# Counting tiny entries only in the first pass of a two-network graph kernel

**Profiler page.** The page is one execution under the profiler, slowest core; times in us unless marked ns, Lnnn a source line. Parts: engine busy times, 40 slices in busy tenths (PEclk is TensorE's granted clock), DMA queues, the critical chain, the costliest instruction groups (busy, mean ns, idle before and its releaser), DMA issues.

```text
span 994.1 us, 11330 instructions
## 1 busy us (share of the span) xinstructions
PE 931.9 (94%) x3457; PEld 629.1 (63%) x3457; DVE 725.9 (73%) x859; ACT 564.5 (57%) x626; POOL 289.9 (29%) x356
## 2 busy tenths in 40 slices
PE   7899999999997888899999589999999999999995
PEld 2355555555554664566666467777878787878783
DVE  3579888888886643777776786797679875987760
ACT  4675585585574442666665346943595349543432
POOL 1125225225314122666665730120112011201011
PEclk9899999999998999999999799999999999999998
DMA  9997777776702549799999999989777987798600
GB/s 310 364 379 227 248 244 226 240 252 216 222 0 85 183 166 346 225 367 364 357 361 211 211 199 215 201 180 215 146 160 159 217 175 142 159 209 168 141 12 15
DMA packets 233065, 211.66 MB, mean 213 GB/s; under 512 B 7384, under 2 KB 171244, under 8 KB 233020
## 3 DMA queue, kind: packets, MB, share of 16 engines
q1 hardware_dynamic: 224048, 205.55, 78.5%
q10 hardware_dynamic: 8492, 4.21, 1.6%
q0 software_dynamic: 480, 1.38, 0.4%
HBM read 206.91 MB, written 4.19 MB: 212 GB/s over the span
## 4 chain that ended last, share of the span: by engine, by line
PE 45%; issue 18%; POOL 17%; DVE 7%; ACT 4%; SPq 4%; DMA 3%; POOLq 0%; ACTq 0%; DVEq 0%
PE ps L1334 11%; PE ps L1329 11%; PE ps L1328 11%; PE ps L1358 4%; DVE ml L1209 3%; POOL ln L720 3%; POOL ln L723 3%; POOL t L745 3%; POOL ln L725 2%; DMA ring<-in_adj_dram 2%; PE ps L632 2%; SPq L456 2%; POOL ln L721 2%; PE ps L1365 1%; PE ps L1268 1%
## 5 line engine op out<-in xcount | busy, mean ns | idle before, releaser
L632 PE MATMUL ps<-ring,xs 128*128 128x512 f32 x512 | 233.0, 606 | 10.8 <-DMA ring<-in_adj_dram 10.8
L1431 ACT ACTIVATE mh<-ring 128x2048 fp32r<-128x2048 f32 x64 | 122.8, 1918 | 145.0 <-PE ps L1334 129.3
L1531 DVE STREAM_TRANSPOSE ring<-ring 128x2048 f32<-128x2048 f32 x64 | 147.7, 2307 | 46.7 <-ACT ring L1440 35.7
L1538 DVE TENSOR_TENSOR ml<-ring,mh 128x2048 fp32r<-128x2048 f32 x64 | 147.5, 2305 | 40.6 <-ACT mh L1431 40.6
L632 PEld LDWEIGHTS ps<-ring,xs 128*128 128x128 f32 x512 | 96.8, 194 | 122.9 <-issue 103.6
L1209 DVE TENSOR_TENSOR ml<-ring,mh 128x1024 fp32r<-128x1024 f32 x96 | 121.2, 1308 | 57.6 <-ACT mh L1064 56.8
L720 POOL TENSOR_TENSOR ln<-mv,lnc 128x4 f32<-128x4 f32 x32 | 32.1, 1003 | 404.4 <-DVE mv L769 404.4
L887 DVE TENSOR_TENSOR acc<-acc,ring 128x2048 f32<-128x2048 f32 x48 | 135.5, 2823 | 17.2 <-DMA ring<-in_adj_dram 12.9
L1064 ACT ACTIVATE mh<-ring 128x1024 fp32r<-128x1024 f32 x96 | 98.7, 1057 | 37.8 <-PE ps L1259 26.6
L1328 PE MATMUL ps<-mh,x1h 128*128 128x512 f32 x256 | 109.9, 429 | 5.8 <-DVE x1l L1412 5.8
L1328 PE MATMUL ps<-mh,vh 128*128 128x512 f32 x256 | 101.4, 396 | 4.8 <-ACT mh L1431 4.8
(11 more groups left out here) (170 smaller groups left out, 1366.1 us busy)
## 6 DMA issues: line engine op xcount, KB each, us to landing
ring<-in_adj_dram SPq DMA_DIRECT2D x119, 1024.0 KB, 6.2
ring<-in_adj_dram SPq DMA_DIRECT2D x260, 256.0 KB, 5.3
xp<-in_x_dram SPq DMA_DIRECT2D x16, 256.0 KB, 7.3
xs<-in_x_dram SPq DMA_DIRECT2D x8, 256.0 KB, 9.0
x_rows<-z ACTq DMA_DIRECT2D x8, 256.0 KB, 6.2
self<-in_L_gnn_x_dram SPq DMA_DIRECT2D x16, 128.0 KB, 3.7
ring<-x_rows SPq DMA_DIRECT2D x8, 256.0 KB, 6.3
xp<-x_rows SPq DMA_DIRECT2D x8, 256.0 KB, 6.6
```

Of the source, the lines that this page charges most:

```text
L632: last = pe.matmul(ps[:, par, :], xs[:, k, :], ring[:, q, b * PANEL:(b + 1) * PANEL], start=(k == 0), stop=(every_edge and k == CHUNKS - 1 ...
L1431: act.activation(pieces(mh, q), turned_slot(q), ACT.Copy).then_inc(hi3, 1)
L1531: dve.transpose(turned_slot(q).rearrange("p (t g c) -> p g t c", t=BLK, c=SQ), ring[:, q % ROW_SLOTS, :].rearrange("p (g t c) -> p g t c", ...
L1538: dve.tensor_tensor(pieces(ml, q), turned_slot(q), pieces(mh, q).bitcast(FP32), ALU.subtract).then_inc(lo3, 1)
```

**Timings so far.**

| what | before |
|---|---|
| median of 3 runs | 995.02 us (994.47 to 997.28) |
| profiled execution | 996.03 us, span 994.1 us |
| TensorE busy | 931.9 us (94%) |
| VectorE busy | 725.9 us (73%) |
| ScalarE busy | 564.5 us (57%) |
| GpSimd busy | 289.9 us (29%) |
| fp32 products of pass 1, L632 | 233.0 us busy, x512 |
| sums of slots on VectorE, L887 | 135.5 us busy, x48 |
| counting on ScalarE in pass 1, L696 and L697 | 80.0 and 75.9 us busy, x40 each |

**Reference program.**

```python
def _layer(h, M, W_in, b_in, W_out, b_out, W_self, b_self, gamma, beta):
    A = M / (jnp.sum(M, axis=0, keepdims=True) + EPS)
    mask = A > THRESH                       # THRESH = 1e-06
    W = jnp.where(mask, A, 0.0)
    T = h @ W_in + b_in
    weighted_sum = jnp.einsum('ji,jd->id', W, T)
    weight_sum = jnp.sum(W, axis=0)
    has_edge = jnp.any(mask, axis=0)
    agg = jnp.where(has_edge[:, None], weighted_sum / (weight_sum[:, None] + EPS), T)
    out = agg @ W_out + b_out + (h @ W_self + b_self)
    ...                                     # layer norm over features
# L0: h = relu(_layer(x, adj, ...)); h = relu(_layer(h, adj, ...)); x = layernorm(x + h)
# L1: for xi in (x, x2): ax = adj @ xi; h = 2 * ax (eps = 0); three times h = relu(h @ W.T + b)
#     x = layernorm(x + concat(h1, h2) @ Wm.T + bm)
```

**Modification.** Pass 1 counts all eight slots of every panel: ScalarE slots 0, 1, 2, 4, 5 and 7 (one more than before), VectorE slots 3 and 6 by one `scalar_tensor_tensor` each, put just before it adds the slot. Pass 3 counts nothing, and its semaphores and waits for the counting are gone.

```diff
-SEEN1 = (0, 2, 4, 6, 7)
-SEEN3_ACT = (0, 1, 2, 3, 5)
-SEEN3_DVE = (4, 6, 7)
-SEEN3_PANELS = (1, 3, 5)
...
+SEEN1 = (0, 1, 2, 4, 5, 7)
+TINY1 = (3, 6)
+COUNTED = PANELS * len(SEEN1)
...
+        junk_d = sb("junk_d", [P, SLOTW], U8, where=first)
...
             # dve_pass1, slot(p, q)
+                if detect and q in TINY1:
+                    dve.wait_ge(S.slot_dve, p * SLOTS + q)
+                    dve.scalar_tensor_tensor(junk_d[:, :], ring[:, q, :], BIG, ring[:, q, :], ALU.is_lt,
+                                             ALU.logical_and,
+                                             accum_out=tiny[:, bass.ds(p * len(TINY1) + TINY1.index(q), 1)])
                 if q == 1:
...
             # act_pass3
-            def count_slot(p, q):
-
-                n = SEEN3_ACT.index(q)
-                col = p * COLS3_ACT + (n + COLS1 - COLS3_ACT)
-                act.wait_ge(seen3_act, count3(p, SEEN3_ACT, q) - STEP3)
-                act.activation(junk3(0, I8), turned_slot(q), ACT.Sign, bias=nbig[:, :],
-                               accum_out=sg[:, bass.ds(col, 1)])
-                act.activation(junk3(1, I8), turned_slot(q), ACT.Exp, scale=-2.0 ** 100,
-                               accum_out=nz[:, bass.ds(col, 1)]).then_inc(seen3_act, STEP3)
...
-                    if detect and counted3(p, par) and q in SEEN3_ACT:
-                        count_slot(p, q)
...
             # dve_pass3
-            def find_tiny(p, q):
-
-                n = SEEN3_DVE.index(q)
-                dve.wait_ge(seen3_dve, count3(p, SEEN3_DVE, q) - STEP3)
-                dve.scalar_tensor_tensor(junk3(2, U8), turned_slot(q), BIG, turned_slot(q), ALU.is_lt, ALU.logical_and,
-                                         accum_out=tiny[:, bass.ds(p * COLS3_DVE + (n - COLS3_DVE), 1)]) \
-                    .then_inc(seen3_dve, STEP3)
...
-                    if counted3(p, par) and q >= 1:
-                        turned_counted(p, q - 1)
...
-                    if detect and counted3(p, par) and q in SEEN3_DVE:
-                        find_tiny(p, q)
```

More of the change, by code:

```diff
@@ L204, in gnn_program @@
         flag_i = sb("flag_i", [P, 1], I32)
-        nz = sb("nz", [P, COLS1 + (PANELS - 2) * COLS3_ACT])
-        sg = sb("sg", [P, COLS1 + (PANELS - 2) * COLS3_ACT])
-        tiny = sb("tiny", [P, (PANELS - 2) * COLS3_DVE])
+        nz = sb("nz", [P, COUNTED])
+        sg = sb("sg", [P, COUNTED])
+        tiny = sb("tiny", [P, PANELS * len(TINY1)])
         fl = sb("fl", [P, 5])
@@ L271, in gnn_program @@
         const_ready = sem("const_ready")
-        seen3_act = sem("seen3_act")
-        seen3_dve = sem("seen3_dve")
         bad_ready = sem("bad_ready")
@@ L1181, in dve_bad @@
             dve.wait_ge(S1.slot_act, PANELS * SLOTS)
-            dve.wait_ge(seen3_act, count3(SEEN3_PANELS[-1], SEEN3_ACT, SEEN3_ACT[-1]))
-            dve.wait_ge(seen3_dve, count3(SEEN3_PANELS[-1], SEEN3_DVE, SEEN3_DVE[-1]))
             dve.scalar_tensor_tensor(sg[:, :], nz[:, :], 2.0, sg[:, :], ALU.mult, ALU.add, accum_out=fl[:, 0:1])
@@ L1305, in turned_slot @@
             return ring[:, SLOTS - 2 + q % 2, :]
[L1307 to L1318, removed]
         def pe_pass3(pe, detect):
@@ L1423, in act_pass3 @@
             act.sem_inc(stored, 16)
-            if detect:
-                act.sem_inc(seen3_act, len(SEEN3_ACT))
             copy_y, norm_a, norm_b = act_post2(act)
@@ L1508, in dve_pass3 @@
             steps = Steps(dve, dve_step3)
-            if detect:
-                dve.sem_inc(seen3_dve, len(SEEN3_DVE))
             layer, residual2 = dve_post2(dve, steps2)
[L1513 to L1518, removed]
             def turn(p, q):
@@ L1567, in panel @@
                         residual2(PANELS - 2)
-                    if counted3(p, par) and q >= 1:
-                        turned_counted(p, q - 1)
-                    if counted3(p - 1, 1 - par) and q == 0:
-                        turned_counted(p - 1, SLOTS - 1)
                     if q + 1 < SLOTS:
```

**Estimate beforehand.** The prediction took TensorE to bound the kernel in pass 1. Its terms summed as 995.0 + 6 + 2 - 1.3 = 1001.7 us; it forecast 1001.5 us, range 996.0 to 1007.5.

**Effect.** Run time stayed within half a per cent, up by 0.43%.

The changed kernel takes 1000.12 us (median of five, 999.59 to 1001.12) against 995.7 us for the one before (five runs): ratio 1.0043, 95% interval 1.0027 to 1.0058, so it is 4.4 us slower. The profiled execution took 999.59 us and has a span of 997.8 us, against 996.03 and 994.1 before.

What follows compares the result with a forecast made beforehand.

Steps and rivals of the forecast that it cites:

- The chain that it named: Pass 1: products, VectorE, GpSimd's factors, normalisation, relus, products; closes within a panel, so panels 2 to 7 lose about 6 us.
- ScalarE's order: Pass 1: slot 1's count before the relus makes TensorE's second layer 0.9 to 1.0 us late in panels 2 to 7.
- VectorE's counts just fit: Pass 1: two counts of 2.28 us per panel bring VectorE to 35.0 us, as its waits for TensorE shrink.
- one delay in panel 1: Pass 1, panel 1: a count before slot 6 delays VectorE by 2.3 us, then factors and column sums, costing 2 us once.
- Pass 3 gives back at most 1.3 us: Pass 3: TensorE idles 0.43 us in the stretch with a counted panel; three such panels give back at most 1.3 us.

**Why the prediction was right in its sum and off in two of its terms.**

The forecast was 1001.5 us, slower with a chance of 0.80; 1000.12 us was measured against 995.7 us before. The chain that it named is the largest single loss, 3.87 us between the two traces, and it is the one that was shown by an experiment. Between the traces some 9.5 us were lost and 5.9 us won. That the sum came within 1.4 us of the measured time is partly luck: terms that were off or not foreseen cancelled. Pass 1 was bound by TensorE, which was busy for all 219.16 us of six panels. ScalarE's added count of slot 1, about 4.1 us, stands in program order between the normalisation and the relus whose result TensorE's second layer needs, and the relus had only 2.2 us of room. Every panel became 0.6 us longer (the first of the six 0.95 us): six panels took 223.03 us. With that count made behind the relus and nothing else changed they took 219.25 us, and the kernel 995.12 us, which is level with the one before (ratio 0.9993, against 1.0044 for the kernel after). Of the 5 us between these two kernels, measured on two chips, the panels account for 3.8.

Term by term:

- **ScalarE's order, forecast 0.9 to 1.0 us in each of six panels, about 6 us.** Right in mechanism, too large: measured 3.87 us, 0.6 a panel. The mis-sized step took the relus to end 5.58 us behind the normalisation (200.17 to 205.75 us), with 4.1 us for the count, and added a latency on top. In the trace after they end 5.21 us behind it (204.12 to 209.33 us), since the count holds the relus up by 3.88 us only (from its start at 204.03 to theirs at 207.91 us; neighbouring activations overlap a little), and TensorE starts the layer 0.06 us later.
- **VectorE's counts just fit, but for one delay in panel 1, forecast 2 us.** Right. In steady panels VectorE works 34.4 of 37.17 us, and with its counts taken out the six panels still took 222.94 us, so VectorE is not the bound. The first factors, which wait for it, come 1.85 us later in the pair of traces, and 2.3 us on average of all. The whole kernel without these counts took 995.05 us, 5 us less than with them; the shift explains about 2.3 us of that, another 2.7 us are a shorter passage between pass 1 and pass 2, for which the counts are not shown to be the cause.
- **Pass 3 gives back at most 1.3 us.** Wrong: it gave back 4.09 us between the first and the last merge, and part of the 1.77 us ahead of it. The step that failed read TensorE's idle time of a counted panel, 0.43 us, as all that the counts cost. Two more waits stood beside it, about 0.3 us each by the lengths of the panels, and were counted as busy time, because the ends of matmuls are modelled and an instruction that starts late still covers its gap. With the counts of pass 3 alone taken out, the kernel before went from 996.82 to 993.8 us, 3.0 us. The Trainium skill, "Perfetto Trace Analysis", section "Identifying the Most-Contended Engine", calls the busy share of matmuls no good measure of how close a kernel is to TensorE's peak, since they are pipelined; of hidden waits it says nothing. This case's trace adds them: 49.57 of 50 us busy in a stretch with a counted panel, beside 1.0 us lost for each such panel.
- **Not foreseen: addresses, 1.8 us gained between the merges.** The shorter count tiles moved the tiles behind them by 128 bytes, and a slot of 24 products in pass 3 went from 5.56 to 5.53 us. With the old addresses put back in the changed kernel, first to last merge took 339.28 us, and not 337.49. These 1.8 us are part of the 4.09 us above.
- **Not foreseen: the passage from pass 1 to pass 2, 3.65 us lost.** The same instructions ran at a mean granted clock of 0.90 over 118.70 us, where it was 0.93 over 115.05 us. As the clock has two levels, 1.2 and 2.4 GHz, those means stand for 2 x 0.10 x 118.70 = 23.7 us and 2 x 0.07 x 115.05 = 16.1 us at the lower one; 7.6 us more, in which half the pace is lost, are 3.8 us (an estimate from means rounded to 0.01, each good to some 1.2 us). Before it fell, TensorE had idled for 1.63 us, waiting for a high part until 339.47 us, and then ran at full clock until about 340.8; the kernel before had the same wait of 1.63 us at that point of its work and kept the full clock after it. What decides it is not settled, nor whether the change causes it: the changed kernel with its count tiles lengthened, so that the tiles behind them lie where they did before, has the same pass 1 and took 114.68 us in its trace. The unchanged kernel before varied from 993.93 us at a mean clock of 0.981 to 1001.76 us at 0.971 over 25 executions.

So errors of opposite sign met: forecast +6, +2 and -1.3 us; measured in the traces +3.9, +1.9 and -5.9 (4.09 and 1.77), and +3.7 in the passage, for which the clock is the likely cause. Of the -1.77 us, 0.7 are the waits in the first half of the first counted panel and some 0.4 the addresses (0.28 a panel); the rest lies within what this stretch, from the sixth store of pass 2 to the first merge, varied from trace to trace, 101.5 to 103.3 us.

**What to carry to other kernels.**

On an engine that is far from full, the place of added work counts, not its sum: look in the timeline for what stands next in program order, who waits for it, and how much room it has; 4.1 us of work on an engine with 12 us idle per panel cost 0.6 us a panel, and moving it behind a 1.4 us stage (the relus) made it free. When TensorE is the bound, small waits are read from the distance between starts of like matmuls, since its busy time hides them. A difference of some microseconds between two traces should be cut at common events before it is put down to the change: here a stretch with a lower clock was 3.65 of the 9.5 us lost, and tile addresses, by estimate, 2.2 of the 5.9 won.

**What the runs showed of the hardware.**

- The pace of TensorE's fp32r products of 512 columns hangs on where tiles start. With `mh`, `ml`, `x1h` and `x1l`, and all else allocated behind the count tiles, 128 bytes below their place before, at it, and 64 bytes below it, a slot of 24 products took 5.53, 5.56 and 5.58 us, and a panel of pass 3 51.13, 51.41 and 51.56 us, each to 0.01 us from panel to panel. The tiles start at multiples of 32 bytes in all three. The Trainium skill, "SBUF — State Buffer", section "Operand start alignment", asks only that an operand start at a multiple of its element size, and says that this is about legality and not speed; all three placements obey it, so here the measurement adds a cost that the page does not deal with. Which of the tiles makes the difference was not tried.
- VectorE's count of a slot took 2.28 to 2.29 us alone and 4.21 us where it ran into GpSimd's 128x1024 addition (4.28 us, of which about 2 us beside the count). Before, the two sums of slots that stood there took 8.30 us together; now the first took 3.92 us, the count 4.21, and the second sum, behind it, 2.28: the slowing moved to the instruction that stood there and did not grow.
- The same instructions, between the end of pass 1 and the first store of pass 2, took 114.7 to 118.8 us in eight traces, longer where TensorE's mean granted clock was lower: 0.94 at 114.68 us, 0.93 at 115.02, 115.05 and 116.23, 0.91 at 116.02 and 118.12, 0.90 at 118.70 and 118.78.
